# A one-core GNN kernel: operands loaded as they lie and turned on TensorE, buckets of 608 places, two iotas issued last

## The chip, the core and the metric

The kernel runs on one core of a Trainium2 chip. The metric is device time in microseconds (us) of one execution. The kernel before takes 3473.17 us (median of 3 runs, 3467.19 to 3477.11).

## The reference

Two layers of a graph network over 6250 nodes (48 features) and 200000 edges sorted by `dst`:

```python
h = relu(layernorm(x))
gate = silu(edge_attr @ W1.T + b1) @ W2.T + b2                    # 200000 x 48
gate = gate + sum(emb[type[src]] * (emb[type[dst]] @ adaptW.T), -1)
cw = where(w < 6, 0.5 * (cos(pi * w / 6) + 1), 0)
msg = gate * h[dst] * (cw * node_vec[dst])
agg = segment_sum(msg, src) / clip(segment_sum(node_vec[dst], src), 1e-8)
x = x + layernorm(h + agg) * gamma + beta
h0 = relu(layernorm(x))
# five times, with self loops and degree weights w:
h = 0.2 * segment_sum(w * h[src], dst) + 0.8 * h0
out = x + h
```

## The kernel before

The program has four stages. Times are from the span's start in the profiled execution.

**Setup** (0 to 230.7 us; the blocks of `build` from `@block.sync` on). Each engine has a program of its own, and semaphores set the order between them.

- SyncE loads `src`, `dst` and the edge weights as 100 rows of 2000 (`raw`), stores tables, and from line 215 (`clear`) writes zeros over six of the eight message tables `msg_tab`. It then writes `first_edges` (L248) and reads it back as one row (L250).
- ScalarE (ACT) issues the loads of the weights, types, features and multiplicities from its own DMA queue (L285 to L304), then the clearing of the first two tables, and only then begins to compute: the copies of the turned edge columns (L309).
- TensorE turns the edge columns (L333), makes the 119 x 119 table of adaptive logits (L338, L340), spreads one row over 128 partitions (L345), and counts the buckets (L351).
- VectorE converts the edges (L384 to L403), splits the logits into three bf16 parts (L407 on), finds where groups of nodes begin (L412), marks buckets (L438), does the first layer norm (L131 to L141), and splits the node rows (L363 to L367) into `image`.
- GpSimd (POOL) gathers each node's row of the logit table into `image`, one indirect DMA for 125 nodes (L267): 20, then 8 gathers of another kind (L275), then 17, then 13 after the buckets are counted, since the last part of `image` is used for that (`LATE`).
- ACT stores `image` as `node_parts` in two halves (L319). The setup ends when every table is stored and every message table is zero.

The weights `W1`, `W2`, `emb`, `adaptW`, and the vectors `node_type` and `node_vec`, are loaded transposed: the access pattern walks the source so that neighbours in SBUF are far apart in DRAM, and each element of 4 bytes is a piece of its own.

```python
a.dma_start(emb_t[:, :], emb.rearrange("n g -> g n")).then_inc(loaded_weights, 16)
a.dma_start(ntype[some, :], node_type.rearrange("(j p) -> p j", p=TE)[some, :]).then_inc(loaded_nodes, 16)
```

**Edge loop** (244 to 2300 us; `layer1_windows`): 100 passes of two halves. Each half makes 8 x 125 messages, and POOL scatters them with 8 indirect DMAs (L748). A message goes to table `i` (of `HT` = 8), bucket `src // 125` (of `LO` = 50), next free place. A bucket has `CAP` = 640 places; the setup counts the fullest bucket of all tables and takes another program where it exceeds `CAP` (L464). Before its first scatter POOL makes seven tables of numbers (iotas, L750 to L756) and counts the semaphore `iotas` up once.

**Units** (2313 to 2660 us): 100 units, two for each bucket number. For each, SyncE loads the bucket from four tables (L731) into one of three slots of `parts_in`:

```python
sp.dma_start(parts_in[:, u % RING, 0, n * TILES:(n + 1) * TILES, :].rearrange("p t f -> p (t f)"),
             msg_tab[u % 2 * (HT // 2) + n][j * CAP:(j + 1) * CAP, :].rearrange("(p t) f -> p (t f)", p=P))
```

So 128 partitions get 5 messages of 50 numbers from each table, 20 in all (`UNIT`). ACT copies the keys of 14 (L999) and makes one-hot tiles of the other 6 (L1004, L1010); VectorE takes the message's upper half off (`rest`, L1148), makes the one-hot tiles of the 14 (L1150), takes the next part off (`low`, L1154); TensorE multiplies all 20 into the node sums (L893). A slot is loaded again when TensorE has finished the unit three before.

**Node layer and propagation** (2660 us to the end): degrees, two layer norms, and five steps as dense matmuls over a count matrix (L1792).

## Time and profile before

| what | value |
|---|---|
| median of 3 runs | 3473.17 us (3467.19 to 3477.11) |
| the profiled execution's own time | 3461.75 us |
| its span, first to last instruction | 3459.8 us |
| mean granted TensorE clock | 0.914 of full speed |
| busy | PE 78%, DVE 76%, ACT 61%, POOL 47% of the span |
| DMA moved | 557.67 MB, 161 GB/s over the span |
| setup, edge loop, units, the rest | 0 to 231, 244 to 2300, 2313 to 2660, 2660 to 3460 us |

The shares of busy time are means over four stages with different limits, so each stage is to be read by itself. In a timeline, a row is a start, a length, an engine (SPq and ACTq are the DMA issues on the queues of SyncE and ACT; their length is that of the issue, not of the transfer), a line, and in brackets what the engine waited for before it.

### The profile page before, as it was taken

The numbers are of one execution on the slowest core, as the hardware profiler recorded it, in microseconds if no ns is written. First come the engines' busy times: TensorE is split into PE (matmuls) and PEld (weight loads), VectorE is DVE, ScalarE is ACT, GpSimd is POOL, SyncE is SP. The second block draws the span as 40 slices with busy tenths as digits, with TensorE's granted clock in tenths as the row PEclk, the third lists the DMA queues.
The fourth block names the chain that finished last, engine by engine and source line by source line (L and its number), as shares of the span: only waits on it lengthen the run. The fifth ranks groups of instructions, "written<-read, shape, count | busy, mean of one in ns | idle before, by whom it ended". The sixth has DMA issues, their size and how long they took to land. (4 is left out here: it accounts for less than half of the span.)

```text
span 3459.8 us, 81889 instructions
## 1 busy us (share of the span) xinstructions
PE 2691.0 (78%) x18617; PEld 1840.4 (53%) x18617; DVE 2612.6 (76%) x9563; ACT 2114.1 (61%) x5087; POOL 1638.7 (47%) x1677
## 2 busy tenths in 40 slices
PE   2418888888888777788888777866665399999999
PEld 1205556555655555566655555545564266666666
DVE  3839999999999999999999999979998711111110
ACT  1008888888888888888888888878886000000000
POOL 0717777777777777777777777750000000000000
PEclk9859999999999999999999999987766699999999
DMA  9964454444444544445544455435553466666765
GB/s 220 402 227 115 116 122 116 123 116 121 117 122 116 123 116 123 117 121 118 120 119 119 120 119 120 117 102 150 150 148 106 177 274 246 276 262 243 279 248 198
DMA packets 429642, 557.67 MB, mean 161 GB/s; under 512 B 202974, under 2 KB 414095, under 8 KB 416524
## 3 DMA queue, kind: packets, MB, share of 16 engines
q1 hardware_dynamic: 306239, 447.04, 43.5%
q10 hardware_dynamic: 69457, 61.43, 5.7%
q0 software_dynamic: 53856, 48.03, 4.5%
q8 instruction: 53, 0.87, 0.1%
q14 instruction: 37, 0.30, 0.0%
HBM read 412.56 MB, written 143.70 MB: 161 GB/s over the span
## 5 line engine op out<-in xcount | busy, mean ns | idle before, releaser
L748 POOL DMA_INDIRECT msg_tab<-msg,target x1600 | 1556.2, 973 | 511.9 <-issue 348.9
L814 PE MATMUL ps_rows<-window,dst_t 128*128 128x168 bf16 x4800 | 465.9, 255 | 294.7 <-DVE msg L1065 294.6
L1792 PE MATMUL ps_prop<-chunk,y_parts 125*96 125x504 fp8e4 (+1 forms) x3000 | 622.4, 367 | 0.0
L918 ACT ACTIVATE gate<-ps_gate,adapt_cw,edge_cols 125x48 f32<-125x48 f32 x1600 | 515.2, 397 | 120.7 <-DVE adapt_cw L1101 111.4
L814 PEld LDWEIGHTS ps_rows<-window,dst_t 128*128 128x128 bf16 x4800 | 386.2, 106 | 349.0 <-DVE msg L1065 346.8
L1089 DVE TENSOR_SCALAR code_hot<-code_iota,code_in 128x400 bf16<-128x400 f16 x1800 | 517.3, 323 | 0.0
L1792 PEld LDWEIGHTS ps_prop<-chunk,y_parts 125*96 125x96 f16 x3000 | 361.2, 123 | 237.2
L1820 DVE TENSOR_TENSOR t<-ps_node,yn 125x192 f32<-125x192 f32 (+1 forms) x65 | 22.8, 350 | 585.9 <-PE ps_node L1770 585.9
L1804 ACT ACTIVATE sums_t<-ps_prop 96x500 f32<-96x500 f32 (+1 forms) x65 | 36.8, 566 | 696.8 <-PE ps_prop L1792 696.8
L1095 DVE SCALAR_TENSOR_TENSOR junk_z<-free_idx,ztype,ps_rows 125x119 bf16<-125x119 f32 x1600 | 460.4, 335 | 0.2 <-DVE ztype L1077 0.2
L844 PE MATMUL ps_count<-code_hot,hi_hot 128*128 128x400 bf16 x1800 | 409.6, 336 | 6.3 <-DVE code_hot L1089 4.5
L940 ACT ACTIVATE off_code<-code_iota,code_in 128x400 bf16<-128x400 f16 x600 | 340.1, 665 | 92.0 <-DVE hi_in L773 92.0
L946 ACT ACTIVATE code_hot<-off_code,ones_col 128x400 bf16<-128x400 bf16 x600 | 333.4, 618 | 23.7
L844 PEld LDWEIGHTS ps_count<-code_hot,hi_hot 128*128 128x128 bf16 x1800 | 245.6, 143 | 162.4 <-ACT slab L929 115.7
L929 ACT ACTIVATE slab<-ps_count 128x400 fp8e4<-128x400 f32 x600 | 306.6, 511 | 9.0 <-PE ps_count L844 3.9
L893 PE MATMUL ps_rows<-parts_in,code_hot 128*128 128x147 bf16 x1400 | 162.9, 288 | 135.8 <-DVE parts_in L1154 135.8
L803 PE MATMUL ps_gate<-w_pair,hid 97*125 97x96 f32 x1600 | 233.0, 294 | 0.0
L893 PEld LDWEIGHTS ps_rows<-parts_in,code_hot 128*128 128x128 bf16 x1400 | 142.6, 151 | 159.3 <-issue 159.3
L787 PE MATMUL ps_mlp<-attr_t,w_pair 80*96 80x500 f32 x400 | 213.8, 616 | 3.4 <-ACT attr_t L903 3.0
L803 PEld LDWEIGHTS ps_gate<-w_pair,hid 97*125 97x125 f32 x1600 | 216.0, 210 | 0.0
L844 PE MATMUL ps_mlp<-code_hot,hi_hot 128*128 128x400 bf16 x600 | 146.5, 353 | 55.5 <-ACT hid L909 55.5
L1116 DVE TENSOR_TENSOR hi_hot<-hi_iota,hi_in 128x1500 bf16<-128x1500 bf16 x200 | 186.6, 933 | 0.0
(229 smaller groups left out, 4216.2 us busy)
## 6 DMA issues: line engine op xcount, KB each, us to landing
chunk<-counts SPq DMA_DIRECT2D x55, 3150.0 KB, 10.3
dst_keys<-dst_rows SPq DMA_DIRECT2D x200, 250.0 KB
parts_in<-msg_tab SPq DMA_DIRECT2D x400, 125.0 KB, 2.2
hi_keys<-hi_rows SPq DMA_DIRECT2D x200, 244.1 KB
counts<-slab ACTq DMA_DIRECT2D x200, 200.0 KB
msg_tab<-zeros SPq DMA_DIRECT2D x30, 1225.0 KB, 26.0
attr<-in_edge_attr_dram SPq DMA_DIRECT2D x200, 156.2 KB
msg_tab<-msg,target POOLq DMA_INDIRECT x1600
```

Source lines behind the costliest of these rows:

```text
L748: p.indirect_dma_start(msg_tab[i], bass.IndirectOffsetOnAxis(ap=target[:, par, i:i + 1], axis=0), msg[:, par, i, :], None).then_inc(scatte ...
L803: m = t.matmul(ps_gate[0:TE, 2 * H * k:2 * H * k + 2 * H], hid[:, par, TE * k:TE * k + TE], w2_pair[:, :], start=True, stop=True)
L814: m = t.matmul(ps_row[:, g, GW * (i % RB):GW * (i % RB + 1)], dst_t[:, par, TE * i:TE * i + P], window[:, par, k, :], start=(k == 0), stop ...
L844: m = t.matmul(ps_bank(k)[:, 0:GN * LO], hi_hot[:, par, :, i], code_hot[:, par, i, :], start=(i % GT == 0), stop=(i % GT == GT - 1))
L893: m = t.matmul(ps_row[:, j % 2, 0:3 * (H + 1)].rearrange("p (k f) -> p k f", k=3), hot_nodes[:, u % RING, :, i] if i < WIDE else hot_last[ ...
L918: m = a.activation(gate[:, par, i, 0:H], ps_gate[0:TE, H * i:H * i + H], ACT.Identity, bias=adapt_cw[:, par, i:i + 1], scale=cw_c[:, bass. ...
L929: a.activation(slab[:, par, k, :], ps_bank(k)[:, 0:GN * LO], ACT.Copy, saturate=False).then_inc(slab_sb, 1)
L940: m = a.activation(off_code[:, i, :], code_iota[:, :], ACT.Square, bias=code_in[:, par, HG - 1, i:i + 1], scale=-1.0)
L946: m = a.activation(code_hot[:, par, (HG - 1) * GT + i, :], off_code[:, i, :], ACT.Relu, bias=ones[:, :], scale=-1.0)
L1089: return v.tensor_scalar(code_hot[:, par, i, :], code_iota[:, :], code_in[:, par, i // GT, i % GT:i % GT + 1], None, ALU.is_equal)
L1095: m = v.scalar_tensor_tensor(junk_z[:, i, :], free_idx[0:TE, 0:NEL], ztype[:, par, i:i + 1], ps_row[0:TE, g, GW * (i % RB) + H + 1:GW * (i ...
L1792: m = t.matmul(ps[0:2 * H, n % BANKS, 0:w], y_parts[:, s % 2, j, :], source[:, :, j, :], start=(j == 0), stop=(j == LO - 1))
```

## The change

Three things are changed together.

- **Loads.** `emb`, `adaptW`, `node_type`, `node_vec`, `W1` and `W2` are loaded as they lie in DRAM into an unused part of the tile `rows` (the two weight pairs into a zeroed block, twice). TensorE turns the six tiles into PSUM (`ps_first`), VectorE copies them to where the old loads had put them, after turning the types into floats. The logits are computed right after, ahead of the edges, on both engines; POOL's first gather waits for `nat_ready` in place of the loads of nodes. The copy of node types now waits for two DMAs in place of six.
- **Buckets.** `CAP` is 608 instead of 640. 4 x 608 messages are 128 x 19, so a unit has 19 tiles instead of 20, and ACT makes 5 of them instead of 6. 608 is no multiple of 128, so each of the four tables now fills 32 partitions with 19 messages (3800 bytes each), instead of 128 partitions with 5 (1000 bytes each). The message tables have 30400 rows and are cleared to 30464, in 5 pieces each instead of 6.
- **Iotas.** `node_iota` and `node_iota_t`, which only the units use, are made after the last scatter is issued; ACT and VectorE wait for `iotas` to reach 2 before the units.

The core of the diff:

```diff
-CAP = 5 * P
+CAP = 608
...
+            spare = rows.rearrange("p j f -> p (j f)")[:, T:LO * (H + 1)]
+            emb_nat, adapt_nat = spare[0:NEL, 0:G], spare[0:G, G:2 * G]
+            w1_nat, w2_nat = spare[0:2 * H, 64:64 + 2 * R], spare[0:2 * H, 144:144 + 2 * H]
+            type_nat, mult_nat = spare[0:LO, 240:240 + TE], spare[0:LO, 365:365 + TE]
...
+            CLEARED = -(-TAB_ROWS // P)
-            WEIGHTS = 12
+            WEIGHTS = 6
+            NAT = 8
...
-                    p.wait_ge(loaded_nodes, 16 * 6)
+                    p.wait_ge(nat_ready, 1)
                     node_rows(0, 2 * LO // 5)
...
                     a.wait_ge(padded, 3)
-                    a.dma_start(emb_t[:, :], emb.rearrange("n g -> g n")).then_inc(loaded_weights, 16)
-                    a.dma_start(adapt_t[:, :], adaptW.rearrange("i k -> k i")).then_inc(loaded_weights, 16)
+                    a.dma_start(emb_nat, emb).then_inc(loaded_nat, 16)
+                    a.dma_start(adapt_nat, adaptW).then_inc(loaded_nat, 16)
+                    a.dma_start(type_nat.bitcast(I32), node_type.rearrange("(j p) -> j p", p=TE)).then_inc(loaded_nat, 16)
+                    a.dma_start(mult_nat, node_vec.rearrange("(j p) -> j p", p=TE)).then_inc(loaded_nat, 16)
+                    a.wait_ge(consts, 2)
+                    for s in range(2):
+                        a.dma_start(w1_nat[H * s:H * s + H, R * s:R * s + R], W1).then_inc(loaded_nat, 16)
+                        a.dma_start(w2_nat[H * s:H * s + H, H * s:H * s + H], W2).then_inc(loaded_nat, 16)
                     for some in (slice(0, SPREAD), slice(SPREAD, TE)):
-                        a.dma_start(ntype[some, :], node_type.rearrange("(j p) -> p j", p=TE)[some, :]
...
+                    t.wait_ge(loaded_nat, 16 * NAT)
+                    t.wait_ge(type_cast, 1)
...
+                        m = t.transpose(to, nat, ident[0:k, 0:k])
+                    m.then_inc(nat_mm, 1)
+                    t.wait_ge(nat_ready, 1)
+                    t.matmul(ps_q[0:G, 0:NEL], adapt_t[:, :], emb_t[:, :], start=True, stop=True).then_inc(qt_mm, 1)
...
                     t.wait_ge(raw_ready, 1)
...
-                    t.wait_ge(loaded_weights, 16 * WEIGHTS)
-                    t.matmul(ps_q[0:G, 0:NEL], adapt_t[:, :], emb_t[:, :], start=True, stop=True).then_inc(qt_mm, 1)
...
+                    v.wait_ge(loaded_nat, 16 * NAT)
+                    link(v.tensor_copy(type_nat, type_nat.bitcast(I32)))
+                    v.sem_inc(type_cast, 1)
+                    v.wait_ge(nat_mm, 1)
...
+                        link(v.tensor_copy(to, at))
+                    v.sem_inc(nat_ready, 1)
+                    v.wait_ge(qt_mm, 1)
...
                     v.wait_ge(loaded_edges, 16 * 3)
...
-    UNIT = HT // 2 * TILES
+    UNIT = HT // 2 * CAP // P
+    SHARE = P // (HT // 2)
...
-                sp.dma_start(parts_in[:, u % RING, 0, n * TILES:(n + 1) * TILES, :].rearrange("p t f -> p (t f)"),
-                             msg_tab[u % 2 * (HT // 2) + n][j * CAP:(j + 1) * CAP, :].rearrange("(p t) f -> p (t f)", p=P)
+                sp.dma_start(parts_in[n * SHARE:(n + 1) * SHARE, u % RING, 0, :, :].rearrange("p t f -> p (t f)"),
+                             msg_tab[u % 2 * (HT // 2) + n][j * CAP:(j + 1) * CAP, :].rearrange("(p t) f -> p (t f)", p=SHARE)
...
-        p.iota(node_iota[:, :], [[1, P]], 0, 0, allow_small_or_imprecise_dtypes=True)
-        p.iota(node_iota_t[:, :, :], [[1, P], [0, WIDE]], 0, 0, allow_small_or_imprecise_dtypes=True)
...
             scatter(2 * b + 1, 1)
+        p.iota(node_iota[:, :], [[1, P]], 0, 0, allow_small_or_imprecise_dtypes=True)
+        p.iota(node_iota_t[:, :, :], [[1, P], [0, WIDE]], 0, 0, allow_small_or_imprecise_dtypes=True).then_inc(iotas, 1)
```

ACT's queue at the start of the setup, before (`ntype` is the types, `xn` the features, `mult` the multiplicities, `w_pair` the weights of the edge network):

```order
L285 DMA emb_t<-in_L_gnn_emb_dram 32x119x1
L286 DMA adapt_t<-in_L_gnn_adaptW_dram 32x32x1
L288 DMA ntype<-in_node_type_dram 112x50x1
L290 DMA xn<-in_x_dram 112x50x48
L292 DMA mult<-in_node_vec_dram 112x50x1
L288 DMA ntype<-in_node_type_dram 13x50x1
L290 DMA xn<-in_x_dram 13x50x48
L292 DMA mult<-in_node_vec_dram 13x50x1
L296 DMA w_pair<-in_L_gnn_W_dram 40x48x1
L298 DMA w_pair<-in_L_gnn_W_dram 48x48x1
```

ACT's queue at the same place in the change (`rows` is the tile that holds the loads as they lie, `msg_tab<-zeros` the clearing):

```order
L292 DMA rows<-in_L_gnn_emb_dram 119x32
L293 DMA rows<-in_L_gnn_adaptW_dram 32x32
L294 DMA rows<-in_node_type_dram 50x125
L295 DMA rows<-in_node_vec_dram 50x125
L298 DMA rows<-in_L_gnn_W_dram 48x40
L299 DMA rows<-in_L_gnn_W_dram 48x48
...
L301 DMA xn<-in_x_dram 112x50x48
L301 DMA xn<-in_x_dram 13x50x48
L304 DMA w_pair<-in_L_gnn_b_dram 1x48
L306 DMA b_pair<-in_L_gnn_b_dram 48x1
...
L222 DMA msg_tab<-zeros 128x2450 x4
L222 DMA msg_tab<-zeros 128x2100
```

The last number of a shape such as 32x119x1 is the run of elements that lie together in DRAM: one before for all weights, types and multiplicities, and 32 to 125 in the six loads that replace them.

VectorE at the start of the setup, before (`raw` is the edges, `rest` and `logit_parts` the logits):

```order
L382 TENSOR_SCALAR tri<-free_idx,part_idx 128x125
L384 CAST raw<-raw 100x2000
L385 CAST raw<-raw 100x2000
L387 TENSOR_SCALAR pair<-raw 100x2000
...
L403 TENSOR_REDUCE flags<-below 100x1
L405 COPY q_t<-ps_q 32x119
L407 COPY rest<-ps_l 119x119
L363 CAST logit_parts<-rest 119x119
```

VectorE at the same place in the change (`ps_first` is where the turned tiles lie):

```order
L395 TENSOR_SCALAR tri<-free_idx,part_idx 128x125
L397 CAST rows<-rows 50x125
L405 COPY emb_t<-ps_first 32x119
L405 COPY adapt_t<-ps_first 32x32
L405 CAST ntype<-ps_first 125x50
L405 COPY mult<-ps_first 125x50
...
L408 COPY q_t<-ps_q 32x119
L410 COPY rest<-ps_l 119x119
L376 CAST logit_parts<-rest 119x119
...
L414 CAST raw<-raw 100x2000
L415 CAST raw<-raw 100x2000
L417 TENSOR_SCALAR pair<-raw 100x2000
```

The logits stood behind the conversion of the edges and stand ahead of it now, with the six copies out of PSUM before them.

POOL at the start of the edge loop, before:

```order
L750 IOTA lo_iota 125x400
L751 IOTA stream_row 1x400
L752 IOTA node_iota 128x128
L753 IOTA node_iota_t 128x1792
L754 IOTA group_code 128x800
L755 IOTA code_iota 128x400
L756 IOTA hi_iota 128x1500
L748 DMA msg_tab<-msg,target 32128x50 x16
```

POOL in the change, from the same place to its last instruction (the rows of the loop between the scatters and its branch are left out):

```order
L774 IOTA lo_iota 125x400
L775 IOTA stream_row 1x400
L776 IOTA group_code 128x800
L777 IOTA code_iota 128x400
L778 IOTA hi_iota 128x1500
L772 DMA msg_tab<-msg,target 30528x50 x16
...
L783 COMPARE_AND_BRANCH
L786 IOTA node_iota 128x128
L787 IOTA node_iota_t 128x1792
```

Two of the seven iotas moved from ahead of the first scatter to behind the last.

## Rows read from the trace of the kernel before

**Rows 1.** Stretches of the setup: busy us and instructions of each engine, PEclk, DMA share, GB/s.
```profile
0.00:20.00 20.00, 0.00 (x0) 0.00 (x0) 4.43 (x16) 0.00 (x0) 3.62 (x12) 1.00 0.83 124
20.00:45.00 25.00, 2.02 (x8) 1.78 (x8) 19.22 (x16) 0.00 (x0) 0.00 (x0) 1.00 1.13 55
45.00:75.00 30.00, 13.37 (x49) 11.05 (x50) 1.79 (x7) 12.44 (x14) 0.00 (x0) 1.00 0.96 398
75.00:205.00 130.00, 40.49 (x208) 23.13 (x206) 91.60 (x128) 3.15 (x3) 69.49 (x58) 0.76 0.99 387
205.00:230.00 25.00, 0.00 (x0) 0.00 (x0) 0.00 (x0) 0.00 (x0) 0.00 (x0) 0.50 0.75 210
```

**Rows 2.** DMA view of 20 to 45 us: packets, and ACT's queue (packets, MB, share).
```profile
q10 hardware_dynamic: 28872, 1.29, 103.4%
```

**Rows 3.** Timeline of the setup, first half: start us, us, engine, line, operation [idle before].
```profile
45.03 13.65 ACTq L215 DMA_DIRECT2D msg_tab<-zeros  x12
...
71.95 0.27 DVE L405 COPY q_t<-ps_q 32x119 f32<-32x119 f32 x1 [32.16 <-PE ps_q L338]
...
78.84 1.88 DVE L412 TENSOR_SCALAR_CACHE_REDUCE below<-ps_first,group_node 128x1600 bf16<-128x1600 f32 x1 [4.09 <-PE ps_first L345]
...
79.99 1.12 POOL L267 DMA_INDIRECT image<-logit_tab,ntype  x1 [75.80 <-DMA logit_tab<-logit_parts]
...
82.09 38.67 SPq L215 DMA_DIRECT2D msg_tab<-zeros  x16
```

**Rows 4.** Timeline of the setup, second half.
```profile
173.88 1.43 DVE L363 CAST image<-rows 125x1225 bf16<-125x1225 f32 x1 [8.26 <-DMA image<-logit_tab,ntype]
...
181.28 41.98 ACTq L319 DMA_DIRECT2D node_parts<-image  x4
...
212.12 0.23 SPq L250 DMA_DIRECT2D first_row<-first_edges  x1
```

**Rows 5.** Timeline of the start of the edge loop.
```profile
232.02 4.59 POOL L753 IOTA node_iota_t<- 128x1792 bf16 x1
...
233.94 6.25 DVE L1026 TENSOR_SCALAR w_below<-free_idx,part_idx 125x128 bf16<-125x128 f32 x1
...
234.37 3.64 SPq L716 DMA_DIRECT2D pair_in<-code_pairs  x4
...
238.12 1.99 POOL L756 IOTA hi_iota<- 128x1500 bf16 x1
...
243.95 0.17 DVE L771 TENSOR_TENSOR code_in<-pair_in,group_code 128x12 f32<-128x12 f32 x1
```

**Rows 6.** The stretch of the 100 units, as in rows 1.
```profile
2313.10:2659.70 346.60, 223.55 (x2000) 200.51 (x2000) 335.37 (x350) 288.13 (x800) 0.00 (x0) 0.69 0.53 147
```

**Rows 7.** Groups of VectorE in the units 2320 to 2650 us: busy, mean ns | idle.
```profile
L1148 DVE TENSOR_TENSOR parts_in<-parts_in 128x1000 f32<-128x1000 f32 x96 | 114.6, 1194 | 9.0 <-DMA parts_in<-msg_tab 8.6
```

**Rows 8.** Timeline of the node layer: a longer operation of the same kind.
```profile
2683.76 2.66 DVE L577 TENSOR_TENSOR hn<-hn,work 125x2400 f32<-125x2400 f32 x1
```

**Rows 9.** Timeline of a unit and of the unit three later, without SyncE.
```profile
2323.01 1.20 DVE L1148 TENSOR_TENSOR parts_in<-parts_in 128x1000 f32<-128x1000 f32 x1
...
2325.13 1.19 DVE L1154 TENSOR_TENSOR parts_in<-parts_in 128x1000 f32<-128x1000 f32 x1
...
2327.55 0.86 PE L893 MATMUL ps_rows<-parts_in,hot_last 128*128 128x147 bf16 x6
...
2332.09 0.23 ACT L999 ACTIVATE unit_keys<-parts_in 128x14 bf16<-128x14 f32 x1 [0.40 <-DMA parts_in<-msg_tab]
...
2333.13 1.19 DVE L1148 TENSOR_TENSOR parts_in<-parts_in 128x1000 f32<-128x1000 f32 x1
```

**Rows 10.** SyncE's queue in 2324 to 2328 us: the four loads of one unit.
```profile
2324.71 1.75 SPq L731 DMA_DIRECT2D parts_in<-msg_tab  x4
```

**Rows 11.** The unit loads, issue to landing, by tile.
```profile
DMA to landing us min/median/max: 1.9/2.2/4.3
```

**Rows 12.** Timeline of POOL's last scatter.
```profile
2307.31 0.96 POOL L748 DMA_INDIRECT msg_tab<-msg,target  x1 [0.30 <-issue]
```

More of the change, by code:

```diff
@@ L205, in build @@
             zeroed, bucket_ready, bucket_mm = sem("zeroed"), sem("bucket_ready"), sem("bucket_mm")
+            CLEARED = -(-TAB_ROWS // P)
             zero_cols = ACC_ROWS // P * (H + 1)
-            zero_pieces = [(c, min(c + zero_cols, TAB_ROWS // P * MW)) for c in range(0, TAB_ROWS // P * MW, zero_cols)]
+            zero_pieces = [(c, min(c + zero_cols, CLEARED * MW)) for c in range(0, CLEARED * MW, zero_cols)]
             ways = [(n, g) for n in (0, 2, 1) for g in range(BT // 4)]
             columns = {0: src_c, 1: dst_c, 2: wt_c[:, :]}
-            WEIGHTS = 12
+            WEIGHTS = 6
+            NAT = 8
             def clear(eng, tables_of):
@@ L214, in clear @@
                     for c, end in zero_pieces:
-                        eng.dma_start(table[0:TAB_ROWS, :].rearrange("(p r) f -> p (r f)", p=P)[:, c:end],
+                        eng.dma_start(table[0:CLEARED * P, :].rearrange("(p r) f -> p (r f)", p=P)[:, c:end],
                                       zeros[:, 0:end - c]).then_inc(zeroed, 16)
@@ L326, in _ @@
                 def _(t):
+                    t.wait_ge(loaded_nat, 16 * NAT)
+                    t.wait_ge(type_cast, 1)
+                    for n, (to, nat) in enumerate(((ps_first[0:G, 0, 0:NEL], emb_nat), (ps_first[0:G, 0, 128:128 + G], adapt_nat),
+                                                   (ps_first[0:TE, 1, 0:LO], type_nat), (ps_first[0:TE, 1, 64:64 + LO], mult_nat),
+                                                   (ps_first[0:2 * R, 2, 0:2 * H], w1_nat),
+                                                   (ps_first[0:2 * H, 2, 128:128 + 2 * H], w2_nat))):
+                        k = nat.shape[0]
+                        m = t.transpose(to, nat, ident[0:k, 0:k])
+                    m.then_inc(nat_mm, 1)
+                    t.wait_ge(nat_ready, 1)
+                    t.matmul(ps_q[0:G, 0:NEL], adapt_t[:, :], emb_t[:, :], start=True, stop=True).then_inc(qt_mm, 1)
+                    t.wait_ge(qt_sb, 1)
+                    t.matmul(ps_l[0:NEL, 0:NEL], q_t[:, :], emb_t[:, :], start=True, stop=True).then_inc(logit_mm, 1)
                     t.wait_ge(raw_ready, 1)
@@ L336, in _ @@
                         m.then_inc(col_mm, 1)
-                    t.wait_ge(loaded_weights, 16 * WEIGHTS)
-                    t.matmul(ps_q[0:G, 0:NEL], adapt_t[:, :], emb_t[:, :], start=True, stop=True).then_inc(qt_mm, 1)
-                    t.wait_ge(qt_sb, 1)
-                    t.matmul(ps_l[0:NEL, 0:NEL], q_t[:, :], emb_t[:, :], start=True, stop=True).then_inc(logit_mm, 1)
                     t.wait_ge(firsts_ready, 1)
@@ L375, in _ @@
                     v.memset(logit_parts[:, :, :], 0.0)
[L376 to L377 removed]
+                    v.memset(w1_nat, 0.0)
+                    v.memset(w2_nat, 0.0)
                     v.memset(half_pi[:, :], PI / 2)
@@ L382, in _ @@
                     link(v.tensor_scalar(tri[:, :], free_idx[:, 0:TE], part_idx[:, 0:1], None, ALU.is_le))
+                    v.wait_ge(loaded_nat, 16 * NAT)
+                    link(v.tensor_copy(type_nat, type_nat.bitcast(I32)))
+                    v.sem_inc(type_cast, 1)
+                    v.wait_ge(nat_mm, 1)
+                    v.wait_ge(padded, 4)
+                    for k, (to, at) in enumerate(((emb_t[:, :], ps_first[0:G, 0, 0:NEL]), (adapt_t[:, :], ps_first[0:G, 0, 128:128 + G]),
+                                                  (ntype[0:TE, :], ps_first[0:TE, 1, 0:LO]), (mult[:, :], ps_first[0:TE, 1, 64:64 + LO]),
+                                                  (w1_pair[:, :], ps_first[0:2 * R, 2, 0:2 * H]),
+                                                  (w2_pair[0:2 * H, :], ps_first[0:2 * H, 2, 128:128 + 2 * H]))):
+                        link(v.tensor_copy(to, at))
+                    v.sem_inc(nat_ready, 1)
+                    v.wait_ge(qt_mm, 1)
+                    v.tensor_copy(q_t[:, :], ps_q[0:G, 0:NEL]).then_inc(qt_sb, 1)
+                    v.wait_ge(logit_mm, 1)
+                    link(v.tensor_copy(rest[:, 0, :], ps_l[0:NEL, 0:NEL]))
+                    split(rest[:, 0, :], rest[:, 1, :], [logit_parts[:, k, H + 1:GW] for k in range(3)])
+                    v.sem_inc(logit_sb, 1)
                     v.wait_ge(loaded_edges, 16 * 3)
@@ L403, in _ @@
                     link(v.tensor_reduce(flags[0:NB, 0:1], below[0:NB, :], AX.X, ALU.max))
-                    v.wait_ge(qt_mm, 1)
-                    v.tensor_copy(q_t[:, :], ps_q[0:G, 0:NEL]).then_inc(qt_sb, 1)
-                    v.wait_ge(logit_mm, 1)
-                    link(v.tensor_copy(rest[:, 0, :], ps_l[0:NEL, 0:NEL]))
-                    split(rest[:, 0, :], rest[:, 1, :], [logit_parts[:, k, H + 1:GW] for k in range(3)])
-                    v.sem_inc(logit_sb, 1)
                     v.wait_ge(firsts_mm, 1)
@@ L994, in scalar @@
         a.wait_ge(slab_out[1], 16 * NB + 16)
+        a.wait_ge(iotas, 2)
         for u in range(UNITS):
@@ L1140, in vector @@
         v.wait_ge(count_mm, NH * HG)
+        v.wait_ge(iotas, 2)
         for u in range(UNITS):
```

14 lines of the change are left out of this document (2 added, 12 removed).

## The prediction, as it was made

> **What bounds the kernel now.** I read the stretches first, because the program has stages with different limits, then the timeline of each stage that the change touches, and then the waits behind the unit loads.
>
> The setup is bound by transfers. In every stretch from 45 to 205 us the DMA engines are busy all the time at 387 to 398 GB/s, and VectorE and POOL are not [rows 1]. The 45 us before are the odd ones: the engines are as busy, yet move 124 and then 55 GB/s [rows 1]. From 20 to 45 us ACT's queue alone takes 103% of the 16 engines' time for 28872 packets that carry 1.29 MB, 45 bytes each [rows 2]: these are the transposed loads. Behind them stands the clearing: ACT issues its part at 45.03 us, and starts to compute 13.65 us later [rows 3]. SyncE's part starts at 82.09 us, since SyncE waits in its queue for the logits, which VectorE waited 32.16 us for; POOL's first gather waited 75.80 us for the same table [rows 3]. At the end VectorE splits the node rows from 173.88 us, ACT issues their stores from 181.28, `first_row` is read at 212.12 when SyncE's clearing has drained [rows 4], and from 205 to 230 us only stores move, at 210 GB/s [rows 1].
>
> The edge loop is the same before and after, apart from its start. There VectorE's `w_below` takes 6.25 us for 125 numbers a partition and ends with POOL's last iota at 240.1 us; the first codes come at 243.95 [rows 5].
>
> The units take 346.6 us for 100, with VectorE busy 335.4 of them [rows 6]. VectorE is the limit there, with 9.0 us of waiting for loads [rows 7].
>
> **The setup: -37 us.** The transposed loads vanish, six loads as they lie take their place, and ACT's clearing moves up. I price the 16 issues ahead of it at 0.8 us each, between nearly nothing and the 1.14 us that a clearing issue takes (13.65 over 12) [rows 3]; so it starts at about 14 us, at 8 in the best case and at 22 in the worst. The logits are a few us of small operations once the loads have landed, so VectorE converts the edges about when it does now; it was through with them at 39.8 us (71.95 - 32.16 [rows 3]), and SyncE's clearing, which needs only that and the logits, can begin near 40 us instead of 82.
>
> What bounds the stage is the bulk of the bytes. From 45 to 205 us the engines moved 30 x 398 + 130 x 387 = 62.3 MB [rows 1]. The clearing loses 8 x (32000 - 30464) rows of 200 bytes, 2.5 MB. The remaining 59.8 MB at the mean of 389 GB/s are 154 us. From 14 us that ends at 168 instead of 205, and the tail of stores behind it keeps its 25 us: **-37 us**.
>
> The chain of computation must not be later than that. ACT is free at 14 + 10 x 1.14 = 25 us instead of 58.7, so the row that VectorE waits for (78.84 us now [rows 3]), the bucket counts, the last gathers and the split (173.88 us now) all move by 33 us. The stores come up at 148 instead of 181 us, still 20 us before the bulk ends, as they now come up 24 us before [rows 4]. So the bulk decides, and the rest is hidden beside it: six transposes, seven copies and one cast are a few us on engines that idle there. Ends: -45 us if the clearing starts at 8 us and the tail shrinks a little, -25 us if it starts at 22 and the stores come late. A loss I exclude: fewer bytes and packets go through the engines that are the limit.
>
> **The start of the loop: -3 us.** `node_iota_t` (4.59 us) goes from POOL's queue ahead of the first scatter, so the last iota ends near 235.5 instead of 240.1 us, and VectorE, which ended with it, comes as much sooner. Then the codes wait for `pair_in`, whose four issues end at 238.0 [rows 5] and land 2.2 us later, by the unit loads [rows 11]: 240.2 us for 243.95, of which I take 3. Ends: -2 and -4.
>
> **The units: -11 us.** Taking parts off is done twice a unit on 950 instead of 1000 numbers. 1000 cost 1.194 us and 2400 cost 2.66 [rows 7, 8], so a number costs 1.05 ns and the 50 cost 52 ns. 100 units x 2 x 52 ns = 10.4 us. The 20th tile on TensorE and one tile on ACT lie beside VectorE and give nothing by themselves.
>
> Against this stands the new load. In a unit that I followed, VectorE is done with a slot at 2326.32 us, TensorE at 2328.41, the loads for the slot's next unit land at 2332.09, and VectorE wants them at 2333.13: 1.04 us of slack [rows 9], in other units none, as the 9.0 us of waiting show [rows 7]. VectorE now comes 0.2 us sooner and TensorE frees the slot 0.1 us sooner. SyncE needs 1.75 us to issue four loads [rows 10], and the last lands 2.2 us after its issue [rows 11]. No row shows a load of 32 partitions with 3800 bytes each. The nearest rows bound it on both sides: in the units the engines move 147 GB/s while busy 0.53 of the time [rows 6], 277 GB/s, so 128000 bytes take 0.46 us; with fewer, longer packets the rate could be the clearing's 398 GB/s [rows 1], 0.31 us for 121600 bytes; with half as many places to write to it could be half of 277, 0.88 us. I take a landing as now, nearest to the loads of almost the same size. Ends: -19 us (no waiting left), 0 (each load 0.4 us later, the waiting grows as fast as the work shrinks).
>
> The Trainium skill ("SBUF — State Buffer", the section on the DMA port swizzle) speaks against this load: 32 neighbouring partitions reach 8 of the 16 ports, 27.2 GB/s each. By it 121600 bytes would take an estimated 0.56 us, where 128000 bytes on all ports take 0.29; the units would then lose about half of their gain. No row of this trace has such a load, so the sum goes by the bounds above.
>
> **The late iotas: 0.** POOL is done issuing at 2308.3 us [rows 12] and the units' stretch starts at 2313.1 [rows 6]. In these 4.8 us `node_iota_t` (4.59 us [rows 5]) fits with the short `node_iota`, just, and without VectorE beside them `node_iota_t` may be as quick as `hi_iota`, 1.99 us for 1500 numbers [rows 5]. Ends: 0 and +1.
>
> **Sum.** -37 - 3 - 11 + 0 = -51 us, between -68 and -26. The profiled execution took 3461.75 us and would take 3411; the median of the runs shown lies 11.4 us above it, so I forecast 3473.2 - 51 = **3422 us**.
>
> **Rivals.**
>
> *ACT held up by its own queue (15%).* SyncE's clearing takes 2.42 us an issue (38.67 over 16) because its queue is full [rows 3]. If ACT's ten cost that much too, ACT is free at 38 instead of 25 us, and the chain gains 21 instead of 33 us. The stores come up 8 us before the bulk ends instead of 20, so more of them lies in the tail: about 1 MB at 210 GB/s, 5 us. Total -46, 3427 us. For it: ACT's queue is filled with the features first. Against: its 12 issues took 1.14 us each with the engines as busy.
>
> *The loads of 32 partitions land 0.4 us later (17%).* Then the units gain nothing: total -40, 3433 us. For it: slack is short wherever the granted clock is low, 0.69 as a mean [rows 6]. Against: 32 packets instead of 128 for nearly the same bytes.
>
> *More comes back (13%).* The clearing starts at 8 us, and no unit waits any more: -45 - 4 - 19 = -68, 3405 us.
>
> *The loads of 32 partitions land late and the units become bound by them (5%).* This is the one that ends slower. The setup and the start give 40 us; to lose them the 100 units must take 0.4 us more each, 3.87 us. A slot's round is three units, 11.6 us then. In the unit of rows 9 the round of the load takes 10.1 us from one first part (2323.0) to the next (2333.13), less 1.04 us of slack and 0.2 us of shorter work, 8.9; so the landing must grow by 2.7 us, and 4.9 us instead of 2.2 is where it decides. At 6 us a round takes 12.7 instead of 10.4, 33 rounds lose 77 us, and the kernel takes 3510. The slowest landing in this stage was 4.3 [rows 11], the median is half of it, so I give slower 2% and the stretch around no change 3%.
>
> *The change doesn't run as written.* If a bucket held more than 608 messages, the kernel would take its other program. The mean is 200000 / 400 = 500, and the inputs' fullest holds 566; I give this nothing.
>
> **Numbers.** Forecast 50%, rivals 15, 17, 13 and 5%. The likeliest sum gives 3422 us. The range takes in the first three rivals and the bounds, with runs that differ by 5 us: 3403 to 3443 us. A measurement of this kernel can tell 0.3%, 10.4 us, from no change; all but the late landing lie beyond that: faster 95%, same 3%, slower 2%.
>
> **What would show it.** Right: ACT's clearing issued near 14 us and SyncE's near 40; no stretch before 45 us with busy engines and 55 GB/s; first gather at 20 to 26 us; the setup's end near 194; first codes some 7 to 10 us after it and not 13; units in about 336 us, VectorE's parts at 1.14 us; the first unit as long after the last scatter as now. Wrong: engines that run below 380 GB/s in the new bulk, a split of node rows later than the end of SyncE's clearing, loads that land in over 2.6 us with VectorE waiting for them, or a first unit that waits for POOL.

## The result, and the profile after

The changed kernel takes 3444.44 us (median of 5 runs, 3439.77 to 3450.68) where the kernel before took 3472.1 (5 runs, 3467.19 to 3477.11): a ratio of 0.9928, 95% interval 0.991 to 0.9946, that is -25 us (-31 to -19; the two medians differ by 27.7). It is faster, as forecast, but by about half of what was forecast: 3444 lies just above the range, which ended at 3443.

The two profiled executions differ by 20.5 us of span (3459.8 and 3439.3), 26.8 without the +6.3 of the edge loop, which `e2_cap` comes back to. Cut at the first iota of the edge loop, the first code, the last scatter and the first and last part of the units:

| stretch | before | forecast | after | change |
|---|---|---|---|---|
| setup | 230.71 | -37 | 210.67 | -20.0 |
| its end to the first code | 13.24 | -3 | 8.68 | -4.6 |
| first code to last scatter | 2063.36 | 0 | 2069.68 | +6.3 |
| last scatter to first part | 5.82 | 0 | 6.34 | +0.5 |
| first to last part of the units | 342.66 | -11 | 339.64 | -3.0 |
| the rest | 804.0 | 0 | 804.3 | +0.3 |

The stretches of the setup after, with the columns of [rows 1]:

```profile
0.00:20.00 20.00, 0.00 (x0) 0.00 (x0) 3.35 (x15) 0.00 (x0) 3.63 (x12) 1.00 0.85 151
20.00:45.00 25.00, 7.77 (x30) 5.91 (x30) 17.77 (x23) 4.53 (x5) 3.04 (x1) 1.00 0.87 292
45.00:75.00 30.00, 13.35 (x40) 9.23 (x39) 21.91 (x27) 8.04 (x9) 21.88 (x21) 1.00 1.01 352
75.00:185.00 110.00, 35.56 (x202) 21.40 (x202) 75.62 (x110) 3.16 (x3) 48.64 (x38) 0.72 0.99 393
185.00:210.00 25.00, 0.00 (x0) 0.00 (x0) 0.00 (x0) 0.00 (x0) 0.00 (x0) 0.50 0.73 191
```

The stretch of busy engines at 55 GB/s is gone. But the first 20 us still run at 0.85 of the engines' time for 151 GB/s, and the full rate comes late. The timeline of the setup after shows why (start us, us, queue or engine, line):

```profile
7.20 18.67 ACTq L301 DMA_DIRECT2D xn<-in_x_dram  x2
...
23.08 0.22 DVE L397 CAST rows<-rows 50x125 f32<-50x125 int32 x1 [18.38 <-DMA rows<-in_L_gnn_W_dram]
...
28.29 11.54 ACTq L222 DMA_DIRECT2D msg_tab<-zeros  x10
...
41.96 4.99 POOL L274 DMA_INDIRECT image<-logit_tab,ntype  x1 [37.77 <-DMA logit_tab<-logit_parts]
...
47.90 109.80 SPq L222 DMA_DIRECT2D msg_tab<-zeros  x30
...
157.56 43.91 ACTq L323 DMA_DIRECT2D node_parts<-image  x4
...
192.24 0.24 SPq L257 DMA_DIRECT2D first_row<-first_edges  x1
```

Two of the 16 issues ahead of ACT's clearing, the loads of `x`, hold its queue for 18.67 us. In the kernel before, the same two issues took 5.36 us:

```profile
21.31 5.04 ACTq L290 DMA_DIRECT2D xn<-in_x_dram  x1
...
34.56 0.32 ACTq L290 DMA_DIRECT2D xn<-in_x_dram  x1
```

The clearing starts at 28.3 us, not 14 (before, 45.03 [rows 3]); the small loads land at 23 us, the first gather runs at 42 and not at 20 to 26. SyncE's clearing starts at 47.9, and the stores come at 157.56, 24 us sooner than before [rows 4] and not 33. The start of the loop and the units after:

```profile
213.33 1.99 POOL L778 IOTA hi_iota<- 128x1500 bf16 x1
...
213.52 1.88 DVE L1051 TENSOR_SCALAR w_below<-free_idx,part_idx 125x128 bf16<-125x128 f32 x1
...
213.88 4.08 SPq L740 DMA_DIRECT2D pair_in<-code_pairs  x4
...
219.35 0.17 DVE L795 TENSOR_TENSOR code_in<-pair_in,group_code 128x12 f32<-128x12 f32 x1
```

`w_below` again ends with POOL's last iota (215.40 and 215.32; before, 240.19 and 240.11 [rows 5]), now 1.9 us long. In the units, VectorE's group (busy, mean ns | idle before) and the loads' landing:

```profile
L1174 DVE TENSOR_TENSOR parts_in<-parts_in 128x950 f32<-128x950 f32 x97 | 110.8, 1143 | 14.8 <-DMA parts_in<-msg_tab 14.3
```
```profile
DMA to landing us min/median/max: 2.2/2.5/3.9
```

An operation became 51 ns shorter, as worked out from [rows 7, 8]; the landing went from 2.2 to 2.5 us [rows 11], and VectorE's waits, those of the first units left out, from 8.6 [rows 7] to 14.3.

### The profile page after: what moved, and what is told of

Read it like the earlier page. It is cut to its first block and busy times, and to the rows that moved or that the text cites. A ratio compares the mean times of both kernels' runs of the same rounds, so it can differ in the third digit from the quotient of the medians.

```text
span 3439.3 us, 81603 instructions
## 1 busy us (share of the span) xinstructions
PE 2712.7 (79%) x18523; PEld 1854.2 (54%) x18523; DVE 2601.0 (76%) x9570; ACT 2079.8 (60%) x4987; POOL 1652.7 (48%) x1677
## 5 line engine op out<-in xcount | busy, mean ns | idle before, releaser
L838 PEld LDWEIGHTS ps_rows<-window,dst_t 128*128 128x128 bf16 x4800 | 378.6, 105 | 362.8 <-DVE msg L1090 358.2
L917 PE MATMUL ps_rows<-parts_in,code_hot 128*128 128x147 bf16 x1400 | 189.1, 320 | 107.3 <-DVE parts_in L1180 107.3
L917 PEld LDWEIGHTS ps_rows<-parts_in,code_hot 128*128 128x128 bf16 x1400 | 163.9, 156 | 134.3 <-issue 134.3
```

What stands on the lines that cost most here:

```text
L838: m = t.matmul(ps_row[:, g, GW * (i % RB):GW * (i % RB + 1)], dst_t[:, par, TE * i:TE * i + P], window[:, par, k, :], start=(k == 0), stop ...
L917: m = t.matmul(ps_row[:, j % 2, 0:3 * (H + 1)].rearrange("p (k f) -> p k f", k=3), hot_nodes[:, u % RING, :, i] if i < WIDE else hot_last[ ...
```

## The experiments

Ratios are to the kernel before on the same chip, with 95% intervals; the base is 3467.3 us (27 runs) for the first four, 3464.0 (7) for the next four, 3462.5 (7) for the last four.

**One part of the change alone (`e1_loads`).** The change, with these lines as before:

```diff
-CAP = 608
+CAP = 5 * P
...
+        p.iota(node_iota[:, :], [[1, P]], 0, 0, allow_small_or_imprecise_dtypes=True)
+        p.iota(node_iota_t[:, :, :], [[1, P], [0, WIDE]], 0, 0, allow_small_or_imprecise_dtypes=True)
         p.iota(group_code[:, :], [[GN * LO, NG]], 0, 0, allow_small_or_imprecise_dtypes=True)
```

> The kernel before with the first part of the change alone: weights, types and masks loaded as they lie and turned on TensorE, logits first. Buckets keep 640 places, the units their 128-partition loads, the two iotas their old place. My theory now (the queues stay blocked by x's 6250 small packets and the raw edge loads, so ACT's clearing starts near 28 us and not 14): the setup ends 13 to 16 us sooner than before (20 us of the whole change less the 6 us that 2.5 MB fewer cleared bytes are worth at 390 GB/s), start of the loop, edge loop and units unchanged: -14 us, about 3458 us. Rival, the prediction's step as it stood: -31 us (37 less 6), about 3441 us.

0.9962 (0.9947 to 0.9977), -13 us. The setup ends at 220.48, -10.2; start of the loop 13.25, edge loop 2062.55 and units 342.5, as before. The setup's term was too large; the rival of -31 falls. The theory's own 13 to 16 us for the setup was missed as well.

**Buckets of 608 alone (`e2_cap`).** In the kernel before:

```diff
-CAP = 5 * P
+CAP = 608
...
-                        eng.dma_start(table[0:TAB_ROWS, :].rearrange("(p r) f -> p (r f)", p=P)[:, c:end],
+                        eng.dma_start(table[0:CLEARED * P, :].rearrange("(p r) f -> p (r f)", p=P)[:, c:end],
...
-                sp.dma_start(parts_in[:, u % RING, 0, n * TILES:(n + 1) * TILES, :].rearrange("p t f -> p (t f)"),
+                sp.dma_start(parts_in[n * SHARE:(n + 1) * SHARE, u % RING, 0, :, :].rearrange("p t f -> p (t f)"),
```

> The kernel before with buckets of 608 places alone, and so with the loads of 32 partitions and 30464 cleared rows in a table. My theory: the units give 3 us instead of 10.4, because a load lands some 0.3 us later (2.5 us instead of 2.2 as the median) and VectorE's waits for it grow from 9 us to 14 to 16; the setup gives up to 6 us of clearing: -5 to -9 us. Rival A: the landing is unchanged, and the units give 10 us: -14 us or more. Rival B: the other pitch of the tables slows the scatters, and the edge loop grows by 6 us as it did in the profiled run of the changed kernel: -1 to -3 us, with first code to last scatter near 2070 us instead of 2063.

0.9981 (0.9971 to 0.9991), -6.6 us. Units 339.4, -3.2; setup -3.1, where the bytes are worth 6. But setups of the same code ended at 230.7 (the kernel before), 232.0 (`e3_iotas`) and 233.9 us (`e4_shape`), so a difference of 3 us between two profiles is not told from nothing. The edge loop of its profile took 2079, 16 us more than before, which the timed runs do not show. Over the twelve profiles of this study and the two above it took 2062.6 to 2066.7 in four kernels with 640 places, and 2063.2 to 2069.8 in nine with 608, this one apart: the +6.3 of the changed kernel lies in what kernels with the same edge loop differ by. Whether 608 costs a microsecond or two there stays open.

**The iotas alone (`e3_iotas`).** In the kernel before, with waits for them ahead of the units on ACT and VectorE:

```diff
-        p.iota(node_iota[:, :], [[1, P]], 0, 0, allow_small_or_imprecise_dtypes=True)
-        p.iota(node_iota_t[:, :, :], [[1, P], [0, WIDE]], 0, 0, allow_small_or_imprecise_dtypes=True)
...
             scatter(2 * b + 1, 1)
+        p.iota(node_iota[:, :], [[1, P]], 0, 0, allow_small_or_imprecise_dtypes=True)
+        p.iota(node_iota_t[:, :, :], [[1, P], [0, WIDE]], 0, 0, allow_small_or_imprecise_dtypes=True).then_inc(iotas, 1)
```

> The kernel before with only the two iotas moved behind the last scatter. My theory: VectorE's first comparison of the loop no longer runs beside POOL's iota, and takes 1.9 us instead of 6.25; the first code comes 4 to 5 us sooner after the first iota of the loop, and the late iotas are hidden but for 0.5 us at most: -4 us. Rival, the prediction's step: only the iota's own 4.59 us are taken from POOL and the codes then wait for the loads: -3 us, with the comparison still near 6 us. Second rival: the four us are taken back later in the edge loop, because the first scatter there waits for its edges: 0.

0.999 (0.998 to 0.9999), -3.5 us. Its start of the loop:

```profile
234.61 1.99 POOL L754 IOTA hi_iota<- 128x1500 bf16 x1
...
235.18 1.50 DVE L1027 TENSOR_SCALAR w_below<-free_idx,part_idx 125x128 bf16<-125x128 f32 x1
...
240.55 0.17 DVE L771 TENSOR_TENSOR code_in<-pair_in,group_code 128x12 f32<-128x12 f32 x1
```

`w_below` is 1.50 us here: it is as long as POOL's iotas last beyond its start. The first code comes 8.60 us after the first iota instead of 13.24, as in the changed kernel. The theory holds, and the first rival falls.

Its units took 339.6 us, though nothing in them was changed: three kernels with the unit loads of before took 339.6 to 342.7. So the -3.0 of the changed kernel is no more than what profiles of the same units differ by; that it falls short of -11 is clear.

**The shape of the unit loads alone (`e4_shape`).** In the kernel before, with `CAP` still 640, so 20 messages for each of 32 partitions:

```diff
-                sp.dma_start(parts_in[:, u % RING, 0, n * TILES:(n + 1) * TILES, :].rearrange("p t f -> p (t f)"),
+                sp.dma_start(parts_in[n * SHARE:(n + 1) * SHARE, u % RING, 0, :, :].rearrange("p t f -> p (t f)"),
```

> The kernel before, with 640 places, and with only the shape of the unit loads changed: four loads of 32 partitions and 4000 bytes each instead of four of 128 partitions and 1000 bytes. Work, bytes and everything else are as before. My theory: the load lands about 0.3 us later in the median, VectorE's waits for it grow by 5 to 9 us over the 100 units, and the units take that much longer: +5 to +9 us, with landings near 2.5 us. Rival: the shape does not matter (landing 2.2 us, waits 9 us, 0 us), and the units of the changed kernel are held by something else, such as the clock.

1.0018 (1.0009 to 1.0028), +6.2 us. The landing and the group:

```profile
DMA to landing us min/median/max: 2.2/2.6/3.9
```
```profile
L1148 DVE TENSOR_TENSOR parts_in<-parts_in 128x1000 f32<-128x1000 f32 x97 | 115.9, 1195 | 13.9 <-DMA parts_in<-msg_tab 13.9
```

With the same work and bytes the waits go from 8.6 to 13.9, as in the changed kernel: the shape makes the load late. First to last part takes 348.5 instead of 342.7. The clock, named as a rival, does not sort the kernels: the changed kernel, `e2_cap`, `s2_no_x` and this one have four narrow loads, a mean granted TensorE clock of 0.52, 0.60, 0.61 and 0.65 in the units, and 14.6, 14.8, 16.4 and 13.9 us of waits from the second unit on; the three with the loads of before have 0.66 to 0.69 and 5.8 to 8.7 us.

**`x` behind the clearing (`s1_x_late`).** In the changed kernel:

```diff
-                    for some in (slice(0, SPREAD), slice(SPREAD, TE)):
-                        a.dma_start(xn[some, :, :], x.rearrange("(j p) f -> p j f", p=TE)[some, :, :]
-                                    ).then_inc(loaded_nodes, 16)
...
                     clear(a, msg_tab[0:NOW])
+                    for some in (slice(0, SPREAD), slice(SPREAD, TE)):
+                        a.dma_start(xn[some, :, :], x.rearrange("(j p) f -> p j f", p=TE)[some, :, :]
+                                    ).then_inc(loaded_nodes, 16)
```

> The changed kernel with ACT's two loads of x moved behind its ten clearing issues. Theory A (engine time): x's 6250 packets of 192 bytes take 31 to 40 ns each, some 13 us of all 16 engines, wherever they stand, and the raw edge loads hold 10 engines until 17 us; only the idle engine time of the first 45 us can be filled, some 6 us. The clearing is issued sooner, and the setup ends 3 to 6 us before 210.7: about 3440 us. Theory B (order in ACT's queue): it was only the issue of x, blocked for 18 us, that held the clearing back; with the clearing issued near 10 us the setup ends 14 to 18 us sooner: about 3428 us.

1.0133 (1.0111 to 1.0156): 46 us slower than before. All theories missed, and the timeline says why:

```profile
9.51 12.23 ACTq L222 DMA_DIRECT2D msg_tab<-zeros  x10
21.77 119.49 ACTq L309 DMA_DIRECT2D xn<-in_x_dram  x2
...
142.59 1.51 ACT L313 ACTIVATE edge_cols<-ps_col 125x400 f32<-125x400 f32 x2
```

The clearing was issued at 9.5, as theory B had it. But among the clearing the issue of `x` takes 119 us instead of 18.7, and ACT cannot copy the edge columns until it is through: 142.6 instead of 41.2. The whole chain behind them moves, and the setup ends at 286.5. The Trainium skill ("DMA: Bandwidth & Descriptors", Queues, rings and completion order) says that a DMA engine takes turns between queues packet by packet; by it a small packet of `x` on ACT's queue would let a long one of SyncE's clearing pass each time. The trace agrees in kind: from 21.77 to 141.26 us ACT's queue moved 6120 packets and the other two 5398 and 960, nearly one for one. No run isolates the turn.

**Without `x` (`s2_no_x`).** In the changed kernel, the load of `x` is left out and its place set to ones:

```diff
-                    for some in (slice(0, SPREAD), slice(SPREAD, TE)):
-                        a.dma_start(xn[some, :, :], x.rearrange("(j p) f -> p j f", p=TE)[some, :, :]
-                                    ).then_inc(loaded_nodes, 16)
+                    a.sem_inc(loaded_nodes, 32)
...
+                    v.memset(xn[:, :, :], 1.0)
```

> The changed kernel without the load of x: x is not read, and VectorE sets its place in memory to ones, so that everything that follows computes on ones. Theory A (engine time): the 13 us of all engines that x's small packets take are saved, and the clearing starts sooner: the setup ends 13 to 18 us before 210.7, three times or more what moving x behind the clearing gives: about 3429 us. Theory B (order in ACT's queue): as much as moving it, 14 to 18 us. Rival C (neither): the raw edge loads and the first issues bound the start, and it gives 3 us or less.

0.9871 (0.9853 to 0.9889), -45 us against before, some 20 more than the change. Its timeline:

```profile
10.81 11.31 ACTq L222 DMA_DIRECT2D msg_tab<-zeros  x10
...
41.01 101.58 SPq L222 DMA_DIRECT2D msg_tab<-zeros  x30
...
49.46 2.17 POOL L274 DMA_INDIRECT image<-logit_tab,ntype  x1 [45.28 <-DMA logit_tab<-logit_parts]
...
153.71 34.15 ACTq L321 DMA_DIRECT2D node_parts<-image  x4
...
196.62 0.61 POOL L773 IOTA lo_iota<- 125x400 bf16 x1 [57.52 <-issue]
```

This is nearly the setup that the prediction described: clearing near 14 and 40 us, end near 194. Only the first gather comes at 49.5 and not at 20 to 26. The setup ends at 196.6, 14.1 us sooner: theory A has the size. Theory B falls, since moving `x` did not give as much, and so does rival C. The first 30 us in the DMA view, of the changed kernel and then without `x`:

```profile
DMA packets 9788, 4.02 MB, mean 134 GB/s; under 512 B 9347, under 2 KB 9475, under 8 KB 9775
```
```profile
DMA packets 3628, 8.80 MB, mean 293 GB/s; under 512 B 2664, under 2 KB 2681, under 8 KB 2981
```

6160 packets fewer (`x` has 6250 rows of 192 bytes, 1.2 MB), and 4.8 MB more moved: at 393 GB/s 12.2 of the 14.1 us.

**The raw edges on more engines (`s3_raw16`).**

```diff
-                    for k, a in enumerate((src, dst)):
+                    for some in (slice(0, 96), slice(96, NB)):
...
-                    v.wait_ge(loaded_edges, 16 * 3)
+                    v.wait_ge(loaded_edges, 16 * 6)
```

> The changed kernel with each of SyncE's three raw edge loads (100 rows of 8000 bytes, which show on 10 of 16 engines) issued as 96 rows and 4 rows. Theory C: the same 300 packets of 500 ns on 16 engines take 9 us instead of 15, the small natural loads that share those engines land near 17 us instead of 23, the first gather and the clearing come some 5 us sooner, and the setup ends 3 to 6 us before 210.7: about 3440 us. Rival: the bulk starts when x's packets are through, and nothing moves (under 1.5 us).

0.9921 (0.9904 to 0.9937), not to be told from the change. The small loads land at 19.8 us instead of 23.1, the clearing is issued at 26.4 instead of 28.3 and the first gather comes at 38.0 instead of 42.0, so the first steps of theory C came. But the setup ends at 212.5, no sooner: the rival holds, and theory C falls.

**One load for a unit (`u3_one_load`).** In the changed kernel:

```diff
+            sp.dma_start(parts_in[:, u % RING, 0, :, :].rearrange("p t f -> p (t f)"),
+                         msg_tab[u % 2][j * UNIT * P:(j + 1) * UNIT * P, :].rearrange("(p t) f -> p (t f)", p=P)
+                         ).then_inc(unit_in[u % RING], 16)
...
-        p.iota(stream_row[:, :, :], [[0, HT], [1, LO]], 0, 0, allow_small_or_imprecise_dtypes=True)
+        p.iota(stream_row.rearrange("o (s n) j -> o s n j", s=2), [[0, 2], [1, HT // 2], [HT // 2, LO]], 0, 0,
```

> The changed kernel with the four tables of a half interleaved in one tensor (a bucket's four pieces of 608 rows lie together), so that a unit is one load of 128 partitions and 3800 bytes instead of four of 32 partitions. Theory (the 32-partition loads are late): VectorE's waits for parts_in fall from 33 us with the first to 24 or less, the landing to 2.2 us or less, and first to last part takes 330 to 333 us instead of 339.6: -7 to -9 us, about 3436 us. Rival: the waits have another cause (the slot is freed too late by TensorE, or the clock), and the units stay at 339 us or so.

0.9872 (0.9855 to 0.989), -44 us against before, some 19 more than the change. First to last part takes 321.3 us, 8.7 below the lower end of what was expected. But the landing did not fall to 2.2 us, as the theory had it: it rose to 3.3.

```profile
2293.90:2619.10 325.20, 220.88 (x1900) 197.46 (x1900) 322.70 (x350) 250.67 (x700) 0.00 (x0) 0.66 0.48 148
```

VectorE is busy 322.7 of 325.2 us, and between units it waits for no load at all.

**The same in four loads over all partitions (`u4_four_wide`), and in four of 32 (`u5_four_narrow`).**

```diff
+            for t, end in ((0, 5), (5, 10), (10, 15), (15, UNIT)):
+                sp.dma_start(parts_in[:, u % RING, 0, t:end, :].rearrange("p t f -> p (t f)"),
```
```diff
+            for n in range(4):
+                sp.dma_start(parts_in[n * 32:(n + 1) * 32, u % RING, 0, :, :].rearrange("p t f -> p (t f)"),
```

> The kernel of u3_one_load with its one load of 128 partitions and 3800 bytes cut into four loads of 128 partitions and 1000, 1000, 1000 and 800 bytes. Four issues again, but every load over all partitions. If the 32 partitions make the load late: the landing is 2.2 us as in the kernel before, the waits between units come back to some 5 to 9 us, not more, and first to last part takes 326 to 333 us: about 3428 us. If the number of issues decides (four of 0.42 us where one of 0.32 stood): the units take 337 to 341 us, as in the changed kernel.

> The kernel of u3_one_load with its one load cut into four of 32 partitions and 3800 bytes, the loads of the changed kernel, but from the interleaved tensor. If the 32 partitions make the load late: landing 2.5 us, waits between units near 14 us, first to last part 338 to 341 us, about 3438 us. If the interleaving of the tables had been what helped u3_one_load: the units stay near 321 to 325 us.

`u4_four_wide` 0.9916 (0.989 to 0.9943), `u5_four_narrow` 0.9928 (0.9909 to 0.9947). First to last part 334.9 and 338.5 us. Landing and group of the wide and then of the narrow:

```profile
DMA to landing us min/median/max: 1.9/2.2/4.0
...
L1176 DVE TENSOR_TENSOR parts_in<-parts_in 128x950 f32<-128x950 f32 x97 | 111.1, 1145 | 11.3 <-DMA parts_in<-msg_tab 11.0
```
```profile
DMA to landing us min/median/max: 2.2/2.6/3.9
...
L1175 DVE TENSOR_TENSOR parts_in<-parts_in 128x950 f32<-128x950 f32 x97 | 111.1, 1145 | 13.7 <-DMA parts_in<-msg_tab 13.6
```

The narrow loads bring back the units of the changed kernel, so the interleaved tensor by itself is not what helped. The timed intervals of the two overlap, so what lies between them rests on the profiles. The landing follows the shape in all four cases, 2.2 us over 128 partitions and 2.5 or 2.6 over 32. But shape is the smaller part: 3.6 us from narrow to wide (the wide loads 1.9 above the 333 expected at most), 13.6 from four wide loads to one. With one load three issues of 0.42 us drop out ahead of the last one, and the one that is left lands in 3.3 us.

Most of the waits that are left stand behind single late landings and not behind the median. The loads that `u4_four_wide` issues in 2477 to 2480 us, a row of the DMA view of 2479.5 to 2480, and VectorE after them:

```profile
DMA to landing us min/median/max: 2.1/2.3/3.9
```
```profile
q8 instruction: 1, 0.02, 12.1%
```
```profile
2482.23 1.15 DVE L1176 TENSOR_TENSOR parts_in<-parts_in 128x950 f32<-128x950 f32 x1 [1.37 <-DMA parts_in<-msg_tab]
```

The last load of that unit took 3.9 us. While it was under way, a queue that the profile labels `instruction` moved one packet of some 16 KB; 12.1% of 16 engines for 0.5 us is one engine for about 1 us. There are 15 or 16 such packets in the units of a kernel. VectorE's part starts 2 to 4 us after one in 12 of the 13 waits of the kernel before (7.9 of 8.6 us), in all 9 of `e3_iotas` (5.8 us), in 13 of the 17 of `u4_four_wide` (10.3 of 11.0), and in 14 of the 30 of the changed kernel (10.9 of 14.6; the 16 others have a mean of 0.2 us). `u3_one_load` has 15 of these packets and no wait. The stretches from 2 to 4 us after a packet are about a tenth of the stage, so this is more than chance. But every run has these packets: it is read from the times and not isolated.

**`x` turned on TensorE (`s4_x_turned`), and both (`b1_turned_one`).** In the changed kernel, and in `u3_one_load`:

```diff
-                        a.dma_start(xn[some, :, :], x.rearrange("(j p) f -> p j f", p=TE)[some, :, :]
+                        a.dma_start(x_nat[some, :], x.rearrange("(j p) f -> j (p f)", p=TE)[some, :]
...
+                            m = t.transpose(turn_at(u)[:, LO * (k - f):LO * (k - f) + LO],
+                                            x_nat.rearrange("j (p f) -> j f p", f=H)[:, k, :], ident[0:LO, 0:LO])
```

> The changed kernel with x loaded as it lies, 50 rows of 24000 bytes, and turned by 48 transposes on TensorE, which ACT copies to x's place between the column copies and the sine. Theory A (x's 6250 small packets cost the engines 13 us and hold ACT's queue): the clearing is issued near 11 to 14 us and the setup ends 9 to 14 us before 210.7, a little less than without x at all (196.6): about 3428 us. Rival: the transposes and copies come in the way of the chain to the bucket counts (they must be over when VectorE starts these at 77 us), the stores come late, and it gives under 5 us.

> Both together: x turned on TensorE as in s4_x_turned, and one load of 128 partitions for a unit as in u3_one_load. The two lie in different stages, so their gains add: 9 to 14 us of the setup and 17 of the units below the changed kernel, about 3409 us, 1.5% below the kernel before. Rival: the earlier start of the loop or the other clock gives some of it back, and it stays above 3416 us.

`s4_x_turned` 0.9915 (0.9898 to 0.9932), -29 us against before. Its setup ends at 203.5, 7.1 us sooner than the change's and 6.9 later than without `x`: between theory and rival. Its timeline:

```profile
7.20 0.78 ACTq L308 DMA_DIRECT2D image<-in_x_dram  x2
...
10.29 17.78 ACTq L228 DMA_DIRECT2D msg_tab<-zeros  x10
...
56.97 1.12 POOL L280 DMA_INDIRECT image<-logit_tab,ntype  x1 [52.79 <-DMA logit_tab<-logit_parts]
...
160.12 34.93 ACTq L335 DMA_DIRECT2D node_parts<-image  x4
...
203.54 0.61 POOL L797 IOTA lo_iota<- 125x400 bf16 x1 [57.87 <-issue]
```

`x` is issued in 0.78 us and the clearing at 10.3. But the stores come at 160.1, and the end follows them by 43.4 us; without `x` it was 153.7 and 42.9, in the changed kernel 157.6 and 53.1. In 170 to 180 us the DMA engines are busy 0.67 of the time, 0.57 without `x`, and 0.94 in the changed kernel. So with the bytes through sooner, it seems to be the chain to the stores that sets the end; no run isolates it. `b1_turned_one` takes 3412.07 us (3409.18 to 3413.82), 0.9852 (0.9835 to 0.9868), -51 us: setup 204.3, first to last part 321.4. It beats both kernels, and the gains add nearly as expected (3409).

## Why the prediction was wrong

**What bounds the kernel** held in the changed kernel: bytes in the setup, VectorE in the units.

**The range** was drawn too narrow by its own sum: the bound of -26 us is 3447, and the range, said to take in the bounds, ended at 3443.

**The setup, -37 us: the mis-sized term is "16 issues at 0.8 us each".** Its upper end, the clearing issued at 22 us, was passed too: 28.3. The price came from clearing issues, but two of the 16 are the loads of `x`, whose 6250 small packets I had counted among the 28872 of the transposed loads [rows 2], though they carry 1.2 of the 1.29 MB there. They stay, and their issue alone took 18.7 us. With 28.3 in place of 14 the step's own sum, 154 us of bulk and 25 of tail, ends at 207; the setup ended at 210.7, so 14 of the 17 us missed are this term. `s2_no_x`, without `x`, gives 14 us back as well. It does not show the rest of the step right: from its clearing at 10.8 the sum ends at 190 and the setup ended at 196.6, with the first gather and the stores later than the step had them. How much of the 14 us is the engines' time for `x`'s packets and how much the blocked queue is not separated. `e1_loads`, with its -13 us, has the same miss. That moving `x` would mend it (theory B) was wrong as well.

**The chain beside the bulk** was said to gain 33 us and gained 24. In the changed kernel that was still hidden; `s2_no_x` and `s4_x_turned` point to the chain setting the end once the bytes are through sooner.

**The start, -3 us:** -4.6 in the changed kernel and in `e3_iotas`, a little beyond its end of -4. The step let the codes wait for `pair_in` and so kept 3 of the 4.6 us. They did not wait for it: in all three kernels shown the first code comes 3.8 to 4.0 us after the end of `w_below`, and VectorE works without a wait in between, so the whole gain of that operation reaches the code.

**The units, -11 us: the step "I take a landing as now" failed.** The work shrank as worked out. The landing grew by 0.3 us, not by 0, which is near the rival of 0.4; that rival gave 0 for the units, and the -3 measured is not clear of that. The waits grew from 8.6 to 14.3 us. `e4_shape` (+6 us with nothing else changed), `u4_four_wide` and `u5_four_narrow` put it down to the shape. The rule of the Trainium skill that the prediction weighed ("SBUF — State Buffer", DMA port swizzle) had the right sign, and its estimate of 0.27 us more is near the 0.3 to 0.4 measured. With wide loads the units come to 334.9, -7.8: part of the term stayed away there as well. The end of -19, with no wait left, is what one load for a unit gives (-21).

**The late iotas** cost +0.5 us at most, inside their ends.

The rival of ACT's queue had the right place and the wrong cause: it was held up, by the issue of a load of many small packets and not by clearing. What stays open is why four wide loads, which land as those of before, leave 11 us of waits where one leaves none. By the medians, three issues more are 1.3 us later and the landing is 1.1 us shorter, which is little. In the case shown it is the last of four, at 3.9 us, that VectorE waits for, and 10.3 of the 11 us come behind an instruction packet; why one load has the slack for these packets and four have not, no run shows.

## What to carry to other kernels

Price an issue by the packets that its load makes and by what the queue and the engines hold at that time, not by a mean over issues: the same 6250 rows of 192 bytes held ACT's queue, and all that ACT computes behind it, for 5.4, 18.7 and 119.5 us. When small transposed loads are taken away, look for the small packets that remain. In this kernel the load that a ring of buffers waits for was best over all partitions and in one issue. Where such a ring has little slack, look for the rare late landings before the median.

## What was not expected of the hardware

- The issue of `x`'s two loads took 5.4 us in the kernel before, 18.7 us in the changed one, 119.5 us among clearing, and 0.78 us as 50 rows of 24000 bytes.
- A `tensor_scalar` of 16000 numbers on VectorE ended 0.08 us after POOL's last iota in all three kernels shown (6.25, 1.88 and 1.50 us long), across several iotas in a row.
- 48 transposes of 50 x 125 on TensorE with copies of some 1.0 us on ACT put 1.2 MB in place, and that setup ended 6.9 us later than one without `x`; with the load in rows of 192 bytes it was 14.1.
- A packet of some 16 KB on a queue labelled `instruction`, one about every 20 us in the units, stood 2 to 4 us ahead of most of VectorE's waits for loads.
